# Attention in a four-layer graph network: row sums and wide reciprocals moved to VectorE, five of eight copies on ScalarE, and a new order of transposes, copies and bursts

**Trace summary.** How to read it: one execution, slowest core, us unless ns; L and a number is a source line. 1 busy time by engine, 2 the same in 40 slices (tenths; PEclk the granted TensorE clock), 3 DMA queues, 4 the chain that set the end, 5 groups by cost and what they waited for, 6 DMA issues and landing times.

```text
span 566.4 us, 13362 instructions; the slowest of 8 cores (562.3 to 566.4 us)
## 1 busy us (share of the span) xinstructions
PE 552.5 (98%) x5128; PEld 470.0 (83%) x5128; DVE 431.4 (76%) x911; ACT 376.9 (67%) x782; POOL 227.2 (40%) x193
## 2 busy tenths in 40 slices
PE   7999999999999999999999999999999999999996
PEld 5768788888884999988899788888888599899886
DVE  3679999999978676563377999999997867546165
ACT  2679999999987344050357999999998744201152
POOL 0548545454045155000373844545503624601042
PEclk8999999999999999999999999999999999999999
DMA  7767722210240000000577212130222000000002
GB/s 199 172 179 182 220 76 49 87 49 29 76 151 0 1 2 1 2 0 1 115 196 273 96 43 91 33 101 2 77 77 76 1 2 1 1 1 1 0 2 74
DMA packets 20706, 38.78 MB, mean 68 GB/s; under 512 B 4576, under 2 KB 11488, under 8 KB 20640
## 3 DMA queue, kind: packets, MB, share of 16 engines
q1 hardware_dynamic: 20640, 37.90, 23.4%
HBM read 24.39 MB, written 2.10 MB: 47 GB/s over the span
## 4 chain that ended last, share of the span: by engine, by line
PE 83%; ACT 6%; SPq 6%; DMA 2%; DVE 1%; issue 1%; POOL 0%; DVEq 0%; ACTq 0%
PE psum L1620 15%; PE psum L1506 12%; PE psum L1507 12%; PE psum L1508 12%; PE psum L1635 9%; PE psum L1576 8%; PE psum L1698 5%; ACT row L852 4%; PE psum L1589 2%; PE psum L1722 2%; PE psum L1738 2%; ACT pT L863 2%; SPq L504 2%; SPq L496 1%; PE psum L1543 1%; PE psum L1639 1%
## 5 line engine op out<-in xcount | busy, mean ns | idle before, releaser
L1175 DVE CUSTOM_DVE_ANT_0 row<-psum,adj_sided,we_neg 128x1024 f32<-128x1024 f32 x120 | 151.2, 1277 | 1.8 <-PE psum L1576 0.9
L852 ACT ACTIVATE row<-row,neg_max 128x1024 f32<-128x1024 f32 x128 | 146.6, 1146 | 2.1 <-DVE neg_max L1175 2.1
L1620 PE MATMUL psum<-ident,row 128*128 128x128 f32 x1024 | 133.2, 273 | 2.0 <-DVE pT L1193 1.7
L1620 PEld LDWEIGHTS psum<-ident,row 128*128 128x128 f32 x1024 | 115.9, 141 | 17.3 <-issue 7.6
L1193 DVE COPY pT<-psum 128x512 f32<-128x512 f32 x128 | 86.9, 681 | 10.8 <-PE psum L1620 10.5
L704 POOL TENSOR_SCALAR adj_sided<-adj_n 128x1024 f32<-128x1024 f32 x15 | 55.0, 3667 | 94.1 <-DVE neg_max L1175 72.0
L1576 PE MATMUL psum<-ks,qs 96*128 96x512 f32 x256 | 86.5, 437 | 2.4 <-DMA qs<-q_lo 1.1
L657 POOL TENSOR_TENSOR rstd<-var_e,nhalf 128x4 f32<-128x4 f32 (+2 forms) x26 | 27.3, 1053 | 127.0 <-DVE minus_mean L1133 73.6
L863 ACT ACTIVATE pT<-psum 128x512 f32<-128x512 f32 x128 | 72.5, 592 | 3.4 <-PE psum L1620 2.0
L1506 PE MATMUL psum<-z_lo,adjT_hi 128*128 128x256 f32 x256 | 74.4, 291 | 0.0
L1508 PE MATMUL psum<-z_hi,adjT_lo 128*128 128x256 f32 x256 | 72.4, 283 | 0.0
(11 more groups left out here) (176 smaller groups left out, 1007.8 us busy)
## 6 DMA issues: line engine op xcount, KB each, us to landing
adjT_raw<-in_adj_turned_dram SPq DMA_DIRECT2D x8, 1024.0 KB, 5.6
adj_n<-in_adj_dram SPq DMA_DIRECT2D x7, 1024.0 KB, 7.8
ks<-k_hi SPq DMA_DIRECT2D x32, 128.0 KB, 2.4
qs<-q_hi SPq DMA_DIRECT2D x52, 64.0 KB, 2.4
ks<-k_lo SPq DMA_DIRECT2D x16, 128.0 KB, 2.4
x<-in_x_dram SPq DMA_DIRECT2D x2, 1024.0 KB, 6.2
qs<-q_lo SPq DMA_DIRECT2D x26, 64.0 KB, 2.3
out_dram<-y_out SPq DMA_DIRECT2D x3, 512.0 KB, 4.9
```

Source lines behind the costliest of these rows:

```text
L852: nc.scalar.activation(row[:, u % ROW_SLOTS, :], row[:, u % ROW_SLOTS, :], ACT.Exp, scale=-1.0, bias=neg_max[:, u:u + 1], accum_out=row_su ...
L1175: nc.vector.tensor_tensor_reduce(row[:, n % ROW_SLOTS, :], score_pair(n), tile, we_neg[:, h:h + 1], 3e38, ALU.add, ALU.min, neg_max[:, n:n ...
L1620: last = nc.tensor.transpose(pT_bank(k)[:, i * P:(i + 1) * P], row[:, u % ROW_SLOTS, j * P:(j + 1) * P], ident)
```

**Old kernel.**

| | before |
|---|---|
| time, median of 3 runs | 568.21 us (567.87 to 570.55) |
| profiled execution, its own time | 568.16 us |
| span of its slowest core | 566.4 us |
| PE busy | 552.5 us (98%) |
| DVE (VectorE) busy | 431.4 us (76%) |
| ACT (ScalarE) busy | 376.9 us (67%) |
| POOL (GpSimd) busy | 227.2 us (40%) |
| PE, DVE, ACT, POOL busy in 80 to 140 us of the span | 59.76, 58.47, 59.40, 32.35 us of 60 |
| ScalarE's copy of a bank, 128 x 512 (L863) | 128 times, 592 ns each |
| granted TensorE clock, mean of the slowest core | 0.993 |

**Computes.**

```python
# layer 0: x = _layernorm(x + attention(x, adj, adj, W_q, W_k, W_v, W_e, W_o)), 8 heads of 32
q, k, v = (h @ W_q.T), (h @ W_k.T), (h @ W_v.T)            # each split into heads
edge_bias = jnp.einsum('bij,h->bhij', edge, W_e[:, 0])
scores = jnp.einsum('bhid,bhjd->bhij', q, k) / math.sqrt(HD) + edge_bias
scores = jnp.where(adj_mask[:, None], scores, -jnp.inf)
attn = jax.nn.softmax(scores, axis=-1)
out = jnp.einsum('bhij,bhjd->bhid', attn, v)
return out.transpose(0, 2, 1, 3).reshape(b, n, D) @ W_o.T
# layer 1, its degrees
d_out = jnp.sum(adj, axis=1)
d_in = jnp.sum(adj, axis=2)
# layers 2 and 3: aggregation with adj, products with weights, relu, layer norms
```

**Modification.** The row sums of the adjacency matrix go from ScalarE (a copy with accumulation over 512 elements) to VectorE (a pairwise add of 256 with 256 elements, with accumulation). VectorE's reciprocal reads the four sums spread to 128 elements and writes the wide tile itself, so that ScalarE's widening and one semaphore go away; it comes two turns later, and it waits until the tile's last reader is done. The copies of each eight banks go from "ADADDAAD" to "DADADAAA" (D VectorE, A ScalarE): three on VectorE, five on ScalarE. TensorE's transposes are dealt out as 12, 8, 12 and 0 over the turns n % 4 = 0, 1, 2, 3, with eight of the first twelve ahead of the burst; before they were 4, 12, 0 and 16, all behind it. The copy of the transposed reciprocals comes one turn later. The number of transposes, copies and multiplications stays.

```diff
--- before.py
+++ after.py
@@ -84,9 +84,8 @@
 
     LAG = 2
     AV_LAG = 2 * G
-    WIDE_LAG = G + 2
-    RECIPROCAL_LAG = G + 1
-    BROADCAST_LAG = 2 * G
+    RECIPROCAL_LAG = 2 * G - 1
+    BROADCAST_LAG = 2 * G + 1
     OUT_LAG = 2 * G + 2
     TURNS = OUT_LAG + UNITS - G + 1
     SCALE = float(HD) ** -0.5
@@ -151,7 +150,6 @@
 
         neg_max = sb("neg_max", [P, UNITS])
         row_sum = sb("row_sum", [P, UNITS])
-        row_inv = row_sum
         row_inv_wide = sb("row_inv_wide", [P, P])
         r_bc = sb("r_bc", [P, P])
 
@@ -171,7 +169,7 @@
         s_deg = sb("s_deg", [P, 2, NT])
         ns_out = sb("ns_out", [P, NT])
 
-        dropped = sb("dropped", [P, HALF], BF16)
+        dropped = sb("dropped", [P, HALF // 2], F32)
 
         x0_at = place[0]
 
@@ -291,7 +289,7 @@
             return Tally(sem(name), per_batch, base)
 
 
-        MOVERS = "ADADDAAD"
+        MOVERS = "DADADAAA"
 
         def v_late(b):
 
@@ -368,7 +366,6 @@
         pT_act = tally("pT_act", moves("A", 2 * UNITS))
         pT_dve = tally("pT_dve", moves("D", 2 * UNITS))
         rinv_done = tally("rinv_done", GROUPS)
-        rinv_wide = tally("rinv_wide", GROUPS)
         av = tally("av", GROUPS)
         r_bc_done = tally("r_bc_done", GROUPS)
         o_norm = tally("o_norm", GROUPS)
@@ -863,25 +860,6 @@
                     nc.scalar.activation(pT[:, u % PT_SLOTS, half * TPH:(half + 1) * TPH, :],
                                          pT_bank(k).rearrange("p (j i) -> p j i", j=TPH), ACT.Copy).then_inc(pT_act.sem, 1)
 
-                def row_degree(t, half):
-
-                    if b == 0 and t == 0 and half == 0:
-                        act.wait_ge(adj_first_in, 16)
-                    elif (t % 2 == 0 or b == 0 and t == 1) and half == 0:
-                        act.wait_ge(adj_in[t // 2].sem, adj_in[t // 2].at(b, 16))
-                    if t >= 1 or half == 1:
-
-                        act.wait_ge(din_done.sem, din_done.at(b, NH * t + half))
-                    nc.scalar.activation(dropped, adj_n[v][:, t, half * HALF:(half + 1) * HALF], ACT.Copy,
-                                         accum_out=d_part[:, 0, t, half:half + 1]).then_inc(din_done.sem, 1)
-
-                def wide_reciprocal(g):
-
-                    act.wait_ge(rinv_done.sem, rinv_done.at(b, g + 1))
-                    nc.scalar.activation(row_inv_wide.rearrange("p (r d) -> p r d", r=G),
-                                         row_inv[:, G * g:G * g + G].unsqueeze(2).to_broadcast([P, G, HD]), ACT.Copy)\
-                        .then_inc(rinv_wide.sem, 1)
-
                 def broadcast_reciprocal(g):
 
                     act.wait_ge(av.sem, av.at(b, g + 1))
@@ -903,19 +881,15 @@
                     if n == LAG + 5 and b > 0:
 
                         act.wait_ge(y_done[1].sem, y_done[1].at(b - 1, TPH))
-                    if n % G == 1 and LAG <= n - 3 < UNITS:
+                    if (n - BROADCAST_LAG) % G == 0 and 0 <= (n - BROADCAST_LAG) // G < GROUPS:
+                        broadcast_reciprocal((n - BROADCAST_LAG) // G)
+                    if LAG < n <= UNITS + LAG:
                         move(n - 3, 1)
-                    if n % G and LAG <= n < UNITS + LAG:
+                    if n % G == 1 and LAG < n < UNITS + LAG:
                         move(n - 2, 0)
-                    if n % G == 2 and n < UNITS:
-                        row_degree(n // H, n % H // TPH)
-                    if (n - WIDE_LAG) % G == 0 and 0 <= (n - WIDE_LAG) // G < GROUPS:
-                        wide_reciprocal((n - WIDE_LAG) // G)
                     if 0 <= n - UNITS - LAG < len(EARLY_ADJT):
                         for k in EARLY_ADJT[n - UNITS - LAG]:
                             adjT_high(k)
-                    if (n - BROADCAST_LAG) % G == 0 and 0 <= (n - BROADCAST_LAG) // G < GROUPS:
-                        broadcast_reciprocal((n - BROADCAST_LAG) // G)
 
                 def normalise(half):
 
@@ -1193,10 +1167,22 @@
                     nc.vector.tensor_copy(pT[:, u % PT_SLOTS, half * TPH:(half + 1) * TPH, :],
                                           pT_bank(k).rearrange("p (j i) -> p j i", j=TPH)).then_inc(pT_dve.sem, 1)
 
+                def row_degree(t, half):
+
+                    ends = adj_n[v][:, t, half * HALF:(half + 1) * HALF]
+                    nc.vector.tensor_tensor_reduce(dropped, ends[:, 0:HALF // 2], ends[:, HALF // 2:HALF], 1.0, 0.0,
+                                                   ALU.add, ALU.add, d_part[:, 0, t, half:half + 1])\
+                        .then_inc(din_done.sem, 1)
+
                 def reciprocal(g):
 
                     dve.wait_ge(probs.sem, probs.at(b, G * g + G))
-                    nc.vector.reciprocal(row_inv[:, G * g:G * g + G], row_sum[:, G * g:G * g + G]).then_inc(rinv_done.sem, 1)
+                    if g >= 1:
+
+                        dve.wait_ge(av.sem, av.at(b, g))
+                    nc.vector.reciprocal(row_inv_wide.rearrange("p (r d) -> p r d", r=G),
+                                         row_sum[:, G * g:G * g + G].unsqueeze(2).to_broadcast([P, G, HD]))\
+                        .then_inc(rinv_done.sem, 1)
 
                 def normalise_out(g):
 
@@ -1229,15 +1215,18 @@
                     if n in (LAG + 4, LAG + 5) and b > 0:
 
                         dve.wait_ge(y_done[n - LAG - 4].sem, y_done[n - LAG - 4].at(b - 1, TPH))
-                    if (n - RECIPROCAL_LAG) % G == 0 and 0 <= (n - RECIPROCAL_LAG) // G < GROUPS:
+                    if n % G == 2 and n < UNITS:
+                        row_degree(n // H, n % H // TPH)
+                        move(n - 2, 0)
+                    if (n - RECIPROCAL_LAG) % G == 0 and 0 <= (n - RECIPROCAL_LAG) // G < GROUPS - 1:
                         reciprocal((n - RECIPROCAL_LAG) // G)
+                    if n == UNITS + 1:
+                        reciprocal(GROUPS - 1)
                     if (n - OUT_LAG) % G == 0 and 0 <= (n - OUT_LAG) // G < GROUPS:
                         normalise_out((n - OUT_LAG) // G)
                     if n % G == 0 and LAG < n < UNITS + LAG:
-                        move(n - 3, 1)
+                        move(n - 3, 0)
                         move(n - 2, 0)
-                    if 0 < n % G < 3 and LAG <= n < UNITS + LAG:
-                        move(n - 2, 1)
                     if n == UNITS + LAG:
                         dve.wait_ge(x_in.sem, x_in.at(b, 16))
                         for i in range(NP // NH):
@@ -1635,7 +1624,7 @@
                             nc.tensor.matmul(out_ps[HD * r:HD * (r + 1), :], v_sb[:, j, h * HD:(h + 1) * HD],
                                              pT[:, u % PT_SLOTS, j, :], start=j == 0, stop=j == NT - 1)
 
-                    pe.wait_ge(rinv_wide.sem, rinv_wide.at(b, g + 1))
+                    pe.wait_ge(rinv_done.sem, rinv_done.at(b, g + 1))
                     nc.tensor.transpose(rinv_ps, row_inv_wide, ident).then_inc(av.sem, 1)
 
                 for n in range(LAG + 1, TURNS):
@@ -1648,19 +1637,25 @@
                         pe.wait_ge(v_dve.sem, v_dve.at(b, 1))
                     if n == AV_LAG:
                         pe.wait_ge(v_dve.sem, v_dve.at(b, 2))
-                    if n % G == 0:
+                    if n == LAG + 1:
+                        turn_probs(0, 0)
+                        turn_probs(0, 1)
+                    elif n % G == 0:
+                        if n < UNITS + LAG:
+                            turn_probs(n - 3, 0)
+                            turn_probs(n - 3, 1)
                         if AV_LAG <= n < AV_LAG + UNITS:
                             product_av((n - AV_LAG) // G)
                         if n < UNITS + LAG:
                             turn_probs(n - 2, 0)
-                    if n % G == 1 and n < UNITS + LAG:
+                    elif n % G == 1 and n < UNITS + LAG:
                         turn_probs(n - 3, 1)
                         turn_probs(n - 2, 0)
-                        turn_probs(n - 2, 1)
-                    if n % G == 3 and n < UNITS:
-                        for u in (n - 3, n - 2):
-                            turn_probs(u, 0)
-                            turn_probs(u, 1)
+                    elif n % G == 2 and n <= UNITS + LAG:
+                        turn_probs(n - 3, 1)
+                        if n < UNITS:
+                            turn_probs(n - 2, 0)
+                            turn_probs(n - 2, 1)
 
                     if n == UNITS + LAG:
                         pe.wait_ge(logits.sem, logits.at(b, UNITS))
```

**Outcome.** Run time went up by 3.0%.

| | before | after |
|---|---|---|
| time | 568.21 us (567.87 to 570.55, 3 runs) | 585.66 us (585.04 to 586.16, 4 runs) |
| profiled execution, its own time | 568.16 us | 585.04 us |
| span of its slowest core | 566.4 us | 583.2 us |

The ratio is 1.0305, with a 95% interval of 1.0278 to 1.0331: the changed kernel is 17 us slower. In some executions, of before and of some of the later kernels, two or more cores ran at a lower granted clock (0.81 to 0.97); the times in the text are from executions without that.

What follows compares the result with a forecast made beforehand. Attention's 32 groups of 7.74 us have three engines over 97% busy; VectorE gets 0.4 us more work per group against at most 0.2 us idle, so periods grow 0.25 to 0.4 us, 8 to 13 us in all: 577 us, range 563 to 587.

Steps and rivals of the forecast that it cites:

- the step of the forecast that carried the direction: VectorE's reciprocal in the attention loop: from 4 to 128 elements at 5.5 ns each, about 0.85 us, 0.68 more per group.
- The step that failed: VectorE's new row sum over 256 pairs in the attention loop: roughly 0.4 us with its accumulator read, scaled from 1277 ns for 1024 elements.
- A smaller step: The first groups of each batch in the attention were to stay as they are.
- The layers behind attention: All layers behind attention were to stay as they are.
- a dearer reciprocal: VectorE's wide reciprocal priced above 5.5 ns an element: the loss reaches 18 us.
- ScalarE's relief: ScalarE per attention group: loses row sum and widening, gains one copy of 0.59 us, about 0.5 us lighter.
- The order of transposes: TensorE's work the same in another order; smoother transposes may take back a little of the waiting for copies.

**Why the change made the kernel slower, and by more than was forecast.**

**The main cause.** VectorE ran out of room. Of what it was given, the row sums of the adjacency matrix cost the time: with them alone back on ScalarE, the kernel took 568.14 us, the time of before (ratio 0.9988, 0.9962 to 1.0013), and the changed one takes 585.66 us. A third to a half of that is a wait. Every row sum reads two operands in SBUF; in the attention's steady part every second one is issued while GpSimd has an operation on SBUF running, and it ends only 0.28 to 0.29 us after that operation's end: 0.42 us became 0.87 to 0.96 in nearly all of them. With the same sums moved to other turns, 28 of the 32 found GpSimd idle and took 0.42 us, and the time was 579.5 to 580.2 us; with a sum of one operand, which leaves out half of each sum, none waited and it was 576.97 us. That it is the second operand in SBUF that makes the sum wait is not shown by itself: the one-operand sum also has no accumulator read. Two instructions of the changed kernel that were issued with GpSimd running differ in both as well: the sum at 121.00 us took 0.96 us instead of 0.42, while a reciprocal (one input) at 107.28 us took 0.94 us, the mean of all 32 being 0.947.

**The wide reciprocal.** It took 947 ns against 173 for four elements, 6.2 ns an element. That was the step of the forecast that carried the direction, and it held: from 195 ns for 8 elements and 173 for 4 the forecast had 5.5 ns an element and 0.85 us. Its 6.2 ns an element are about five times the 1.2 ns an element of the add and row extreme (1255 ns for 1024). But the reciprocal isn't the cause by itself. With the row sums taken off VectorE and the wide reciprocal left there, nothing is lost (568.14 us): VectorE was busy for 59.41 of 60 us, so the copy that went to ScalarE (0.68 us) had made just room for it. With row sums and widening both on ScalarE, in the same order of transposes and copies, the kernel took 573.26 us, so the reciprocal's move gains some 5 us where VectorE has room. With the reciprocal alone undone the kernel still took 577.64 us, ratio 1.0155 (1.0104 to 1.0207).

**The step that failed.** The forecast priced the row sum at about 0.4 us by its number of elements, as if nothing else could hold it up; the wait for GpSimd was in none of its terms. It had 0.4 us more work per group for VectorE, 0.2 us of idle time to put against it, a period 0.25 to 0.4 us longer, and 577 us. With GpSimd idle, the row sum does take 0.42 us, and in those groups the period went from 7.74 to 8.03 us, 0.29 more: as forecast. In the others it went to 8.5, and what it has above 8.03 is what the sum waited: 8.49 us where the sum took 0.87, 8.56 where it took 0.95. The mean is 8.26, and 0.52 us times 32 groups is an estimate of 16.6 us, instead of the 8 to 13 forecast. GpSimd's 32 us of work in the 60 us of that stretch stood in the profile of before; the forecast didn't lay the new instruction against it. With the wait avoided, by one operand or, for 28 of the 32 sums, by another turn, the runs measured 577.0 to 580.2 us.

A smaller step failed as well: the forecast left the first groups of each batch as they were. In the first batch, two of their row sums waited longest, 2.40 and 2.08 us, and by the third burst the kernel was 2.8 us late (62.27 and 65.07 us). The layers behind attention did stay: from the last burst (434.22 us before, 451.09 after) to the end of the span it is 132.2 and 132.1 us.

That the measured 585.66 us still lies under the 587 us at the end of the forecast's range is luck. The forecast reached for a loss of 18 us by a dearer reciprocal, and at 947 ns instead of 0.85 us that adds 0.1 us a group, by estimate 3 us in all, about as much as the add and row extreme gave back (four a group, 1255 instead of 1277 ns). The groups without a wait are 0.29 us longer, by estimate 9.3 us in all; what took the loss from there to 17 was a wait that the forecast didn't have.

**ScalarE's relief.** The forecast had ScalarE about 0.5 us lighter per group. That was right in sign and bought nothing: ScalarE was busy 59.40 us of 60 before and 54.12 after, and the difference is idle time in which its exponentials wait for VectorE's row extremes. The relief matters with VectorE free. With the new order alone, row sum and widening still on ScalarE, the kernel took 573.26 us, ratio 1.0087 (1.0068 to 1.0106), with ScalarE busy for 60.00 of 60 us and a period of 7.92 us; with the row sum taken off ScalarE and halved to one operand on VectorE, the period was 7.55 us.

**The order of transposes.** The forecast gave it a small gain at most. The profile after has TensorE idle for 15.0 us ahead of transposes, waiting for VectorE's copies, which looks like a fault of the order. VectorE's lateness explains it: in the same order with the row sums and the widening on ScalarE, TensorE was busy for 59.67 of 60 us, and with the narrow reciprocal and a row sum of one operand (half of each sum left out) for 60.00; in the latter the period was 7.55 us and the kernel took 562.6 to 564.0 us, beside 568.9 to 570.1 us of before.

**Why the parts don't add up.** With the reciprocal alone undone 8.0 us came back; with the wait avoided 5.5 to 6.1 us (sums in other turns, four still waiting) or 8.7 (one operand); with the row sums undone all 17. When the reciprocal alone was undone, VectorE reached its row sum earlier after GpSimd had started (5.0 us instead of 5.45), while GpSimd's operation still ended 6.1 us after its start, so the row sum grew to 1.33 to 1.41 us in the steady part and every second group stayed at 8.5 us, though the others fell to 7.57. A wait for another engine's end is a meeting point: what is saved ahead of it is waited away.

**What to carry to other kernels.**

Where three engines are each busy for over 97% of a stage, price each moved instruction on the engine that receives it, by its own rows, and a reciprocal by its elements, at 6.2 ns each here. Before an instruction like this row sum goes to VectorE, look at the timeline for what GpSimd runs in that turn: with GpSimd idle it took 0.42 us, with GpSimd running mostly 0.87 to 0.96. Put it where GpSimd is idle (579.5 to 580.2 us here), or leave it on ScalarE (568.14 us). When periods alternate between two values, compare the same instruction's duration in a long and a short one before looking at averages.

**What the runs showed of the hardware.**

- The fused add of 256 pairs on VectorE, with both inputs in SBUF, issued while GpSimd works on SBUF, ends 0.28 to 0.29 us after GpSimd's running operation ends (read for the sums issued at 71.37, 87.89, 121.00 and 137.60 us, and at 87.33 us with the narrow reciprocal). GpSimd's next operation starts 0.08 us after the one before it, 0.20 to 0.21 us ahead of the sum's end; it took 2.43 to 2.45 us in these cases and 2.38 to 2.40 in the steady part with the sums in other turns, where none waited.
- Issued right behind the start of a GpSimd operation, the row sum doesn't wait, and GpSimd's operation gets longer: 2.68 us instead of 2.39 (sum at 326.18 us, 0.01 us behind), and 4.10 us where, with a sum of one operand, the same one took 3.76 (sum at 319.71 us, 0.18 us behind).
- VectorE's add and row extreme with one operand in PSUM and one in SBUF, 128x1024, showed no such wait: 1255 to 1277 ns on average in all kernels, with GpSimd busy for more than half of the stretch, and at most 1285 ns in the changed kernel.
- The wait isn't marked as idle time: it lies inside the instruction's own span, so that VectorE reads as busy for 59.84 of 60 us.
